# A graph network in one kernel: 196 edge tiles for 200, the base stage's DMAs on SyncE, the output bias on GpSimd

### What does this kernel compute?

```python
h = relu(layernorm(x))
x = x + L0(h)      # for each of 2 blocks: h = relu(graph_norm(x)); x = gatv2(h, src, dst, edge_attr_16)
h = relu(layernorm(x))
x = x + L1(h)
# gatv2, 4 heads, self loops added:
f = leaky_relu(xl[src] + xr[dst] + ee);  logits = einsum('ehc,hc->eh', f, att)
alpha = softmax of logits over the edges of each dst
out = segment_sum(xl[src] * alpha, dst).mean(heads) + bias
# L1:
out = mlp(concat(x[row], edge_attr_64))          # W1a, batch norm, relu, W2a
mean = segment_sum(out, col) / max(count, 1)
out = mlp(concat(x, mean))                       # W1b, batch norm, relu, W2b + b2b
```

### Which lines change?

TILES is now derived from the number of edges: 196 tiles, 49 chunks. An odd number of chunks makes the last pair of the edge network a half one, COLS (columns of the node table cleared in a logits stage for each chunk) is 9, and the second edge phase runs NCH + 6 slots. SyncE issues gat_base's loads and stores, and gat_base's buffers lie beside the set-up buffers. In node_out GpSimd adds the output bias, up to four steps ahead, in X's five buffers. The rows of ones of R are written at the start of the first edge phase.

```diff
@@ sizes @@
-TILES, CT = 200, 4
+CT = 4
+TILES = -(-E // (CT * P)) * CT
...
+NP = -(-NCH // 2)
...
-COLS = 8
+COLS = 9
@@ build @@
                 with parts:
                     gat_weights(nc, block, early, m, weights, parts)
                     setup_edges(nc, block, early, m, parts)
-                norm_coefficients(nc, block, early, m, "gn0", m["AB"], a["gn_mean_scale"][0:1, :], gn0)
-                meet(nc, early, "norm0", block.tensor, block.scalar, block.vector)
-                gat_base(nc, block, early, a, m)
+                    norm_coefficients(nc, block, early, m, "gn0", m["AB"], a["gn_mean_scale"][0:1, :], gn0)
+                    meet(nc, early, "norm0", block.tensor, block.scalar, block.vector)
+                    gat_base(nc, block, early, a, m)
@@ gat_base @@
+        @block.sync
+        def _(sp):
+            for s in range(NSUP + 3):
+                k = s % 2
+                if s <= NSUP:
+                    p, t = (TAIL, 1) if s == NSUP else (P, SUP)
+                    if s >= 2:
+                        sp.wait_ge(hidden, USES + NB * (s - 1))
+                    sp.dma_start(X[k][0:p, 0:t, :], rows_of(source, s)).then_inc(loaded[k], 16)
+                if s >= 2:
+                    p, t = (TAIL, 1) if s - 2 == NSUP else (P, SUP)
+                    sp.wait_ge(out, USES + NB * (s - 2) + (1 if s - 2 == NSUP else NB))
+                    sp.dma_start(rows_of(table, s - 2), Y[k][0:p, 0:t, :]).then_inc(stored[k], 16)
+            for k in range(2):
+                sp.wait_ge(stored[k], 16 * (NSUP // 2 + 1))
...
-            def pair_of_steps(i, last=False):
-                for k in range(2):
-                    step(i, k)
-                    load(i + 1, k, tail=last and k == 1)
-                for k in range(2):
-                    store(i, k)
...
-            with act.Fori(0, NSUP // 2 - 1) as i:
-                pair_of_steps(i)
...
+            two_by_two(act, NSUP, step, tail=True)
@@ edge_network @@
-    STILL = NCH - 3
+    STILL, MORE = NCH - 3, 6
...
-        for p in range(NCH // 2):
+        for p in range(NP):
...
-            for j in range(2 * CT):
+            for j in range(tiles(p)):
...
+        for k in range(ROWS):
+            nc.vector.memset(R[k][C:C + 1, :], 1.0).then_inc(ready, 1)
+
         for slot in range(LAST):
...
-        for c in range(NCH + 4):
+        for c in range(NCH + MORE):
...
-        for k in range(ROWS):
-            nc.vector.memset(R[k][C:C + 1, :], 1.0).then_inc(ready, 1)
-
@@ node_out @@
         @block.vector
         def _(dve):
-            def bias(s):
-                (p, t), n = shape(s), STEPS + s
-                x = X[n % TAIL_RING][0:p, 0:t, :]
-                dve.wait_ge(loaded[n % TAIL_RING], 16 * (n // TAIL_RING + 1))
-                nc.vector.tensor_tensor(x, x, m["b2b"][0:p, :].unsqueeze(1).to_broadcast([p, t, C]), ALU.add).then_inc(biased, 1)
-
-            bias(0)
             for s in range(STEPS):
-                if s + 1 < STEPS:
-                    bias(s + 1)
                 if s >= RING:
                     dve.wait_ge(stored[s % RING], 16 * (s // RING))
                 dve.wait_ge(biased, s + 1)
...
         @block.gpsimd
         def _(pool):
+            def bias(s):
+                (p, t), n = shape(s), STEPS + s
+                x = X[n % TAIL_RING][0:p, 0:t, :]
+                pool.wait_ge(loaded[n % TAIL_RING], 16 * (n // TAIL_RING + 1))
+                nc.gpsimd.tensor_tensor(x, x, m["b2b"][0:p, :].unsqueeze(1).to_broadcast([p, t, C]), ALU.add).then_inc(biased, 1)
+
+            for s in range(TAIL_RING - 1):
+                bias(s)
             for s in range(STEPS):
                 p, t = shape(s)
+                if s + TAIL_RING - 1 < STEPS:
+                    bias(s + TAIL_RING - 1)
                 pool.wait_ge(out, units(s)[-1] + 1)
                 pool.dma_start(rows_of(out_table, s), Y[s % RING][0:p, 0:t, :]).then_inc(stored[s % RING], 16)
```

More of the change, by code:

```diff
@@ L45 @@
 BIG = float(2.0**100)
-WIN = E // NCH
 GATHERED = 16 * CT
 AHEAD = 16
-COLS = 8
+COLS = 9
 ZCOLS = NSUB * SUB // 2 * P + TAIL
@@ L802, in step @@
                                          scale=AB[0:p, 0:1]).then_inc(hidden, 1)
[L804 to L820, removed]
-            def pair_of_steps(i, last=False):
-                for k in range(2):
-                    step(i, k)
-                    load(i + 1, k, tail=last and k == 1)
-                for k in range(2):
-                    store(i, k)
-            for k in range(2):
-                load(0, k)
-            with act.Fori(0, NSUP // 2 - 1) as i:
-                pair_of_steps(i)
[L833 to L839, removed]
+            two_by_two(act, NSUP, step, tail=True)
         @block.vector
@@ L984, in _ @@
             for k in range(2):
-                sp.wait_ge(stored[k], 16 * PARTS * (NCH // 2))
+                sp.wait_ge(stored[k], 16 * PARTS * (-(-(NCH - k) // 2)))
             sp.wait_ge(cleared, 16 * (-(-GRID // COLS) + 1))
@@ L1548, in edge_network @@
     LAST = NCH + 3
-    STILL = NCH - 3
+    STILL, MORE = NCH - 3, 6
+    assert second_slot(NSUP * NB) + 2 <= STILL - 1 + NCH + MORE - 1 and settled_slot(NSUP) + 2 <= STILL - 1 + NCH + MORE - 1
     ROWS = 3
@@ L1555, in bufs @@
         return [ctx.enter_context(nc.sbuf_tensor(f"{stage}_{name}{k}", list(shape), dt)) for k in range(n)]
-    ZE, = bufs("edge_z", 1, P, EP // 2)
+    ZE, = bufs("edge_z", 1, P, NP * CH)
     G = bufs("changes", RING, P, 2 * CT, C)
@@ L1610, in half, with tiles, brought @@
         return slice(c % 2 * C, (c % 2 + 1) * C)
+    def tiles(p):
+        return min(2 * CT, TILES - 2 * CT * p)
+    def brought(p):
+        return 16 * sum(tiles(q) for q in range(p % 2, p + 1, 2))
     def z_edge(c):
@@ L1766, in _ @@
     def _(pool):
-        for p in range(NCH // 2):
+        for p in range(NP):
             if p >= 2:
-                pool.wait_ge(gathered[p % 2], 32 * CT * (p // 2))
+                pool.wait_ge(gathered[p % 2], brought(p - 2))
             if p >= RING:
                 pool.wait_ge(added, p - RING + 1)
-            for j in range(2 * CT):
+            for j in range(tiles(p)):
                 t = 2 * p * CT + j
@@ L1779, in sums @@
         def sums(p):
-            if p < NCH // 2:
+            if p < NP:
                 if p >= RING:
                     sp.wait_ge(centred, p - RING + 1)
-                sp.dma_start(XB[p % RING][:, :, :], m["XBS"][:, 2 * p * CT:2 * (p + 1) * CT, :]).then_inc(xb_loaded[p % RING], 16)
+                sp.dma_start(XB[p % RING][:, 0:tiles(p), :], m["XBS"][:, 2 * p * CT:2 * p * CT + tiles(p), :]
+                             ).then_inc(xb_loaded[p % RING], 16)
         def attributes(c):
@@ L1809, in count @@
             nc.vector.bn_stats(m["stats"][0:rows, j, :], ZE[0:rows, j * CH:j * CH + min(CH, E - 2 * j * CH)])
+        for k in range(ROWS):
+            nc.vector.memset(R[k][C:C + 1, :], 1.0).then_inc(ready, 1)
         for slot in range(LAST):
             p, odd = divmod(slot, 2)
-            if not odd and 0 < p <= NCH // 2:
+            if not odd and 0 < p <= NP:
                 n = p - 1
-                r = RE[n % 2]
+                r, w = RE[n % 2], tiles(n)
                 dve.wait_ge(rooted, n + 1)
-                nc.vector.reciprocal(r[:, 3, :], r[:, 3, :]).then_inc(inverted, 1)
+                nc.vector.reciprocal(r[:, 3, 0:w], r[:, 3, 0:w]).then_inc(inverted, 1)
                 dve.wait_ge(inverted, n + 1)
[L1819 to L1823, removed]
+                nc.vector.scalar_tensor_tensor(CE[n % 2][:, 0:w, :], CE[n % 2][:, 0:w, :], 0.0,
+                                               r[:, 3, 0:w].unsqueeze(2).to_broadcast([P, w, C]), ALU.max, ALU.mult).then_inc(scaled, 1)
+            if odd and p < NP:
+                w = tiles(p)
+                k, x, r = p % RING, XB[p % RING][:, 0:w, :], RE[p % 2]
+                dve.wait_ge(gathered[p % 2], brought(p))
                 dve.wait_ge(xb_loaded[k], 16 * (p // RING + 1))
-                nc.vector.tensor_tensor(x, G[k][:, :, :], x, ALU.add).then_inc(added, 1)
+                nc.vector.tensor_tensor(x, G[k][:, 0:w, :], x, ALU.add).then_inc(added, 1)
                 dve.wait_ge(added, p + 1)
-                nc.vector.tensor_reduce(r[:, 0, :], x, AX, ALU.add).then_inc(meaned, 1)
+                nc.vector.tensor_reduce(r[:, 0, 0:w], x, AX, ALU.add).then_inc(meaned, 1)
                 dve.wait_ge(meaned, 2 * p + 1)
-                nc.vector.tensor_scalar(r[:, 1, :], r[:, 0, :], -1.0 / C, None, ALU.mult).then_inc(meaned, 1)
+                nc.vector.tensor_scalar(r[:, 1, 0:w], r[:, 0, 0:w], -1.0 / C, None, ALU.mult).then_inc(meaned, 1)
                 dve.wait_ge(meaned, 2 * p + 2)
@@ L1832, in _ @@
                     dve.wait_ge(turned, 2 * p - 2)
-                nc.vector.tensor_tensor(CE[p % 2][:, :, :], x, r[:, 1, :].unsqueeze(2).to_broadcast([P, 2 * CT, C]),
```

(17 more changed lines are left out.)

### Where does the old version spend its time?

The page is one execution under the profiler, slowest core; times in us unless marked ns, Lnnn a source line. Parts: engine busy times, 40 slices in busy tenths (PEclk is TensorE's granted clock), DMA queues, the critical chain, the costliest instruction groups (busy, mean ns, idle before and its releaser), DMA issues. The chain is left out here.

```text
span 2318.9 us, 26632 instructions
## 1 busy us (share of the span) xinstructions
PE 1613.7 (70%) x7359; PEld 908.0 (39%) x7359; DVE 1491.4 (64%) x2412; ACT 848.4 (37%) x1466; POOL 1457.1 (63%) x1436
## 2 busy tenths in 40 slices
PE   6618869887299991887854989806777576664345
PEld 6516733332144440222212444404444275653345
DVE  6765578885677673555646655516877576662587
ACT  5403357885000001888850000004545443341025
POOL 7767777772077776777711777757777478777101
PEclk9859989999599995899986999958888877775668
DMA  7826633433255541233322755436666354421667
GB/s 259 275 48 209 230 119 115 118 119 96 63 181 172 153 137 36 79 99 91 98 73 89 223 184 182 138 111 227 236 211 231 98 200 180 176 98 46 287 277 325
DMA packets 199879, 364.64 MB, mean 157 GB/s; under 512 B 60354, under 2 KB 116682, under 8 KB 199614
## 3 DMA queue, kind: packets, MB, share of 16 engines
q1 hardware_dynamic: 130990, 274.49, 34.3%
q0 software_dynamic: 46704, 52.62, 8.7%
q10 hardware_dynamic: 22048, 35.93, 4.6%
HBM read 242.86 MB, written 125.80 MB: 159 GB/s over the span
## 5 line engine op out<-in xcount | busy, mean ns | idle before, releaser
L1520 POOL DMA_INDIRECT table_x<-gv_out,sidx x200 | 194.8, 974 | 163.9 <-ACT gv_out L1502 106.3
L1520 POOL DMA_INDIRECT table_dy<-gv_out,sidx x200 | 194.8, 974 | 158.6 <-DVE gv_out L1452 98.9
L1520 POOL DMA_INDIRECT table_mean<-en_out,sidx x200 | 230.6, 1153 | 94.6 <-issue 59.5
L1774 POOL DMA_INDIRECT en_changes<-table_dy,gidx x200 | 226.3, 1131 | 76.4 <-issue 60.2
L893 POOL DMA_INDIRECT gs_rows<-table_x,gidx x200 | 203.6, 1018 | 72.9 <-issue 60.2
L412 POOL DMA_INDIRECT edge_channels<-in_x,gidx x200 | 205.0, 1025 | 67.5 <-issue 60.2
L412 POOL DMA_INDIRECT edge_channels<-table_x,gidx x200 | 192.1, 960 | 69.2 <-issue 60.7
L1387 PE MATMUL bank<-gv_weighted,wout 128*64 128x512 f32 x400 | 205.7, 639 | 25.8 <-DVE gv_weighted L1428 25.7
L1696 ACT ACTIVATE en_node_hidden<-bank,AB 128x384 f32<-128x384 f32 x66 | 43.9, 665 | 444.2 <-PE bank L1666 442.4
L1022 PE MATMUL bank<-gl_difference,wedge 80*128 80x512 f32 x400 | 200.5, 624 | 0.0
L1014 PE MATMUL bank<-gl_destination,wself 64*128 64x512 f32 x200 | 115.7, 660 | 81.9 <-DVE gl_self L1157 75.8
(11 more groups left out here) (289 smaller groups left out, 3852.2 us busy)
## 6 DMA issues: line engine op xcount, KB each, us to landing
gv_alpha<-alpha_row SPq DMA_DIRECT2D x400, 128.0 KB
h_channels<-in_xT SPq DMA_DIRECT2D x13, 960.0 KB, 7.8
table_x<-h_centred SPq DMA_DIRECT2D x13, 960.0 KB, 4.8
gb_rows<-table_x ACTq DMA_DIRECT2D x13, 960.0 KB, 6.3
table_x<-gb_next ACTq DMA_DIRECT2D x13, 960.0 KB, 8.3
en_node_sum<-in_x SPq DMA_DIRECT2D x13, 960.0 KB
en_node_change<-table_dy SPq DMA_DIRECT2D x13, 960.0 KB
en_node_first<-table_x SPq DMA_DIRECT2D x13, 960.0 KB
```

The lines of the kernel that those rows point to most:

```text
L1520: pool.indirect_dma_start(table[:, :], bass.IndirectOffsetOnAxis(ap=m["sidx"][:, t:t + 1], axis=0), OE[k][:, j, :], None, bounds_check=N - ...
L1774: pool.indirect_dma_start(G[p % RING][:, j, :], None, m["DY"][:, :], bass.IndirectOffsetOnAxis(ap=m["gidx"][:, t, 0:1], axis=0)).then_inc( ...
```

### How fast was the old version?

| | |
|---|---|
| median of 3 runs | 2322.02 us (2318.80 to 2326.11) |
| profiled execution, its own time | 2320.97 us |
| its span in the profile | 2318.9 us |
| TensorE busy | 1613.7 us (70%) |
| VectorE busy | 1491.4 us (64%) |
| GpSimd busy | 1457.1 us (63%) |
| ScalarE busy | 848.4 us (37%) |
| moved by DMA | 364.64 MB, mean 157 GB/s |

### What did the forecast say?

The prediction took GpSimd's indirect DMAs to pace five long stages, TensorE the base and first logits stages, and transfers the last: 2322 - 27 - 14.5 - 2 = 2278 us, range 2262 to 2296 us.

### Faster or slower?

Change in run time: -1.7%.

The changed kernel takes 2283.41 us, median of 4 runs (2277.61 to 2286.71), against 2320.41 us before in the same comparison: a ratio of 0.9829, 95% interval 0.9807 to 0.9850. About 37 us are won. The profiled execution took 2277.61 us, its span is 2275.7 us.

What follows compares the result with a forecast made beforehand.

Steps and rivals of the forecast that it cites:

- Tiles times pace, 27 us for five stages: Five long stages paced by GpSimd's indirect DMAs: four tiles less, at 1.28 to 1.46 us a tile, win 27 us.
- GpSimd hardly pauses between 640 and 2120 us: Five long stages: GpSimd issues one indirect DMA per tile almost without pause, so time saved there is all on the path.
- Base stage and first logits, 14 to 15 us: Base stage and first logits, TensorE busy: earlier loads 4.8 us, earlier stores 5, one chunk less some 4.9.
- a part of 2 for the softmax: Softmax rows two parts in a hundred shorter and the rows of ones moved together give 2 us.
- The output bias costs nothing on VectorE: Last stage: DMA engines are full, share 1.01 at 410 GB/s; removing 2.16 us additions only frees VectorE to wait.
- "I count nothing" for the addition on GpSimd: Last stage: moving the bias addition to GpSimd, ahead of the store it issues, was counted as no gain or loss.
- The forecast's way to a slower kernel: Last stage: GpSimd adds in 8.6 us, twelve steps take 109 us, not 60; kernel ends at 2327 us; slower 0.02.

### Why was the prediction right, and which of its terms were off?

The forecast was 2278 us in a range of 2262 to 2296 us; 2283.4 us were measured, 37.0 less than before. The main cause is the padding: 196 tiles in place of 200 in seven loops. With 200 tiles put back and everything else as changed, the kernel took 2318.4 us, 35.0 more than the changed kernel and level with the kernel before (ratio 0.9993, interval 0.9979 to 1.0007), and node_hidden, the stage ahead of the last coefficients, began 38.0 us later than with 196. The base stage's DMAs, put back on ScalarE, cost 12.9 us, and the output bias, put back on VectorE, won 9.9. The three together make 35.0 + 12.9 - 9.9 = 38.0 us, against 37.0 measured.

**Tiles times pace, 27 us for five stages: right in kind, somewhat small.** The forecast took four tiles less, at the mean time of a tile, in each of the five stages that GpSimd paces. From before to after the traces show 4.9, 4.8, 6.5, 11.4 and 8.5 us, 36.1 in all (the second with its softmax). With the 200 tiles alone put back the five are 5.0, 6.9, 8.1, 8.1 and 3.3 us, 31.3 in all, and that is the padding's share. The second edge phase shows how much differs from one execution to another: 305.7 us before, 300.6 with the 200 tiles put back, and 295.0 to 300.0 in six kernels with 196.

The forecast also said that GpSimd hardly pauses between 640 and 2120 us. That holds inside the stages; between them it stood idle for 9.6, 95.5, 15.6 and 33.9 us, and what comes behind the last tile lies there. In the first edge phase the last gather was issued at 1827.39 us before and at 1785.62 after, and issuing won 7.9 us; from there to the edge coefficients it took 22.2 us before and 18.2 after, as the last pair of chunks is a half one with 49 chunks. With 200 tiles put back it took 22.5 us again. This shorter end behind the last tile is the term that the forecast left out. VectorE's work on the half pair in the timeline of after:

```profile
...
1789.21 0.42 DVE L1819 TENSOR_TENSOR en_sums<-en_changes,en_sums 128x256 f32<-128x256 f32 x1 [0.67 <-DMA en_changes<-table_dy,gidx]
1790.33 0.42 DVE L1827 TENSOR_TENSOR en_centred<-en_sums,en_rows 128x256 f32<-128x256 f32 x1
1806.73 1.22 DVE L1960 TENSOR_TENSOR_SCAN en_summed<-en_goes_on,en_relu 65x512 f32<-65x512 bf16 x1 [2.96 <-ACT en_relu L1929]
...
```

Its groups are 128 x 256 elements in 0.42 us, not 128 x 512 in 0.69. Another 1.7 us of the 11.4 come from the rows of ones, which the change writes earlier: from the edge coefficients to VectorE's first scan it took 4.8 us before and 3.1 after, and 3.1 with 200 tiles too. In the timeline of before the three rows stand ahead of that scan:

```profile
1851.83 1.57 DVE L1949 MEMSET en_relu<- 1x512 f32 x3 [2.24 <-ACTq L208]
1854.28 1.22 DVE L1969 TENSOR_TENSOR_SCAN en_summed<-en_goes_on,en_relu 65x512 f32<-65x512 bf16 x1 [0.88 <-ACT en_relu L1935]
...
```

Some 2 us were lost again between the first scan and the first scatter (8.0 us before and with 200 tiles, 10.2 after), where a step of the nodes' work falls in between.

**Base stage and first logits, 14 to 15 us: right.** For SyncE's earlier loads and the earlier stores the forecast had 9.8 us (4.8 and 5). The changed kernel's trace shows 12.2 (4.4 at the start, 7.8 inside), and those of five other kernels with the same base stage 9.3 to 12.1. Logits and softmax won 5.5 us; forecast were 4.9 for the one chunk of logits that goes, and a part of 2 for the softmax. With ScalarE issuing the DMAs again, in the old order, the base stage ended 12.4 us later, the first scatter came 12.1 us later, and the kernel took 2296.3 us. Between 180 and 280 us VectorE waited 21.5 us for stores before and 26.0 us in that kernel, and TensorE 8.4 us for ScalarE in both; after, VectorE doesn't wait for a store there, TensorE waits 5.7 us for ScalarE, and it is busy for 109.6 of 116 us in place of 103.2. Whether the issuing engine or the order of the stores wins this is not shown.

**The output bias costs nothing on VectorE, as the last stage waits for its transfers: right, within 2 us.** With the bias left out altogether the last stage took 69.5 us, with it on VectorE 71.5, though the 13 additions take 28 us: without them VectorE waits for stores instead. The core's 16 DMA engines are busy for 0.97 to 1.01 of the time there, at 389 to 410 GB/s.

**"I count nothing" for the addition on GpSimd: wrong, it costs 10 us.** This is the step that failed. The two traces show 10.3 us, and with the bias put back on VectorE the kernel took 2273.5 us, 9.9 less than the changed one. The forecast looked at the last stage alone, and there it saw what the change frees and that the addition stands ahead of the store, but it gave that no cost, and did not ask what the new addition collides with ahead of the stage. Of the loss, 6.6 us lie ahead of the stage. GpSimd starts its additions as soon as rows are loaded, while VectorE works out the coefficients, and two of VectorE's products on 64 x 1 elements take 2.79 and 4.15 us in place of 0.15. Each ends as an addition ends. In two more kernels with these five early additions they took 2.72 and 4.15, and 2.87 and 4.14 us; with the bias on VectorE, or left out, 0.15 each. With two additions early and the rest held back until the coefficients were done both took 0.15 us. With four early, because the store was issued first, the product that had met the fifth was short again and the other still took 2.79 us. The Trainium skill, in "SBUF — State Buffer", section "Who interferes with whom", says that a VectorE instruction with two SBUF inputs contends with a GpSimd instruction that reads SBUF, since its second input comes through a read interface that the two share. The trace agrees: the products with two SBUF inputs waited, a copy of the same 64 x 1 elements (0.15 us) and a sum with a constant (0.14 us) beside the running additions did not.

The other 3.7 us lie in the last stage, 76.0 us in place of 72.3, and its transfers fall to 348 GB/s with 0.95 of the DMA engines' time. With the bias back on VectorE the stage took 71.5 us. Two waits in that stage of the changed kernel:

```profile
DVE no_out L2114 <- DMA out<-no_out: 27.1, 8, 8.2
POOL tail_rows L2126 <- DMA tail_rows<-table_xa: 10.9, 5, 5.5
```

VectorE waits for stores for 27.1 us, and GpSimd, which has to issue them, for its loads for 10.9. Issuing the store ahead of the addition left the stage at 73.7 us. That is 2.3 us less, but the stage with the same code took 76.0, 76.1 and 78.1 us in three kernels. TensorE may have a part in it. In the changed kernel it stands for 4.9 us, waiting for VectorE, and for 4.8 us later, and its granted clock is 0.50, the lower of its two levels, from 2223.3 to 2230.1 us and again from 2240.4 for 6.8 us. With the bias on VectorE, or left out, it has no pause over 1.5 us in this stage while it has work, and once at 1.00 the clock stays there to the end of its work. All five traces with the addition on GpSimd show such pauses and such a fall. Whether the order, the length of the addition or the clock costs these 3.7 us stays open.

**The forecast's way to a slower kernel, GpSimd adding four times as slowly as VectorE: it did not come.** No row stood behind the four. The addition takes 4.2 us against 2.16, 1.95 times. The Trainium skill, in "GPSIMD Engine Reference", section "Elementwise — side-by-side cycle accounting", gives 4497 ns against 2293 ns for a like sum of 2048 elements, 1.96 times, and the trace agrees.

The total came out near in part by luck, because errors cancelled: in the two traces 53.8 us were won up to node_hidden where 43.5 were summed, and 10.6 were lost from there on where nothing was counted. That makes 43.2 us, but the changed kernel's trace is of its fastest run; by the medians the change won 37.0.

The costliest groups of after on GpSimd, in the page's form, show both sides: the indirect DMAs keep their length (972, 1146 and 1112 ns, before 974, 1153 and 1131), 196 of them in place of 200, and at the end a new group of 55.4 us.

```profile
L1502 POOL DMA_INDIRECT table_dy<-gv_out,sidx x196 | 190.5, 972 | 157.3 <-DVE gv_out L1434 99.3
...
L1502 POOL DMA_INDIRECT table_mean<-en_out,sidx x196 | 224.6, 1146 | 89.8 <-issue 57.6
L1763 POOL DMA_INDIRECT en_changes<-table_dy,gidx x196 | 218.0, 1112 | 76.6 <-issue 59.7
...
L2126 POOL TENSOR_TENSOR tail_rows<-tail_rows,b2b 128x1920 f32<-128x1920 f32 (+1 forms) x14 | 55.4, 3965 | 85.7 <-DMA tail_rows<-table_xa 85.6
```

### What carries over to other kernels?

Where an engine issues one descriptor list per tile, count the tiles of padding: four of 200 tiles in seven loops were worth 35 to 38 of 2320 us, and in one stage the drain behind the last tile shrank by 4 us beside what pace times tiles says. Additions that an engine does while it would otherwise wait for transfers can be nearly free (2.0 of 28 us here); before moving them, see what ends the wait, and what the new engine runs beside. Work that is issued early on GpSimd can land beside a serial chain of small VectorE instructions, and each with two inputs in SBUF may wait until the GpSimd instruction beside it ends.

### What did the runs show of the hardware?

In these traces a VectorE instruction with two SBUF inputs that starts beside a running addition of GpSimd ends when the addition ends, however small it is: 2.79 and 4.15 us for 64 x 1 elements, 0.15 us alone. VectorE's sums with one input in PSUM were not stretched: of the changed kernel's sums of 128 x 384 elements in the last stage, the 20 that lie wholly inside an addition took 0.55 us each, as did the 35 that touch none.

TensorE's granted clock fell to 0.50 for 6.8 us at a time after pauses of 4.9 and 4.8 us in the last stage. In an 8 us stretch with one such fall it ran 37 matmuls in 6.55 us of busy time, and at 1.00 75 of the same in 8.00.
